# A token tower on one core: sixteen blocks written out instead of looped, block 0's chain moved ahead in the preamble, and block 1's first steps moved later in block 0

## The edit

All 16 blocks are written out. In the preamble, TensorE transposes all the table's tiles early, multiplies only three table tiles ahead of block 0's attention, and eight idle-filling matmuls are gone. ScalarE copies two table tiles before its first rounding of W1, and makes xT before x_hi for block 0. VectorE makes one low half of W1, not four, ahead of block 0's residual, normalises two of block 0's four tiles (the other two stay on ScalarE), does the subtraction of the two top logits, and puts the gates ahead of the last low halves of W1 and of W2's. GpSimd adds the bias to a second pair of table tiles after block 0's shift, and the table's stores go out in another order. TensorE waits for the low halves expert by expert in block 0 instead of for all eight ahead of it, spreads block 0's gates after chunk 3 instead of 1, and takes the steps of block 1's front one to two chunks later.

```diff
+FIRST_LATER = 3
+TAB_STORE_ORDER = (0, 4, 6, 2, 8)
         def run_blocks(body_of):
-            eng, body = body_of
-            body(0, 0)
-            body(1, 1)
-            with eng.Fori(1, blocks // 2 - 1) as j:
-                body(j * 2, 0)
-                body(j * 2 + 1, 1)
-            body(blocks - 2, 0, rows_left=False)
-            body(blocks - 1, 1, rows_left=False, front_left=False)
+            _, body = body_of
+            for b in range(blocks):
+                body(b, b % 2, rows_left=b < blocks - 2, front_left=b < blocks - 1)
...
-            for j in range(0, tab_tiles, TAB_STORE):
+            for j in TAB_STORE_ORDER:
...
             def exps(a):
-                pool.wait_ge(top_ok, a * TILES + TILES)
-                pool.tensor_tensor(top_rel[:], top[:, :, 1], top[:, :, 0], ALU.subtract).then_inc(top_rel_ok, 1)
+                if not first(a):
+                    pool.wait_ge(top_ok, a * TILES + TILES)
+                    pool.tensor_tensor(top_rel[:], top[:, :, 1], top[:, :, 0], ALU.subtract).then_inc(top_rel_ok, 1)
...
             add_bias(0)
-            add_bias(2)
             rstd_of(moments_ok, var_eps_ok, rstd_ok, 0)
             shift_of(0)
+            add_bias(2)
             exps(0)
...
             def normalise(a, par):
                 act.wait_ge(shift_ok, a + 1)
-                for t in range(TILES):
+                for t in range(TILES // 2 if first(a) else TILES):
...
             def x_high(a, par):
                 act.wait_ge(xT_psum, a + 1)
-                round_off(x_hi[:, par, :], even[:], x_hi_ok)
-                act.activation(xT[:], even[:], ACT.Copy).then_inc(xT_ok, 1)
+                if first(a):
+                    act.activation(xT[:], even[:], ACT.Copy).then_inc(xT_ok, 1)
+                    round_off(x_hi[:, par, :], even[:], x_hi_ok)
+                else:
+                    round_off(x_hi[:, par, :], even[:], x_hi_ok)
+                    act.activation(xT[:], even[:], ACT.Copy).then_inc(xT_ok, 1)
...
-            w1_high(range(0, 4))
-            tab_rows(range(0, 4))
-            w1_high(range(4, EXPERTS))
-            tab_rows(range(4, TAB_EARLY))
+            tab_rows(range(0, 2))
+            w1_high(range(0, 1))
+            tab_rows(range(2, TAB_EARLY))
+            w1_high(range(1, EXPERTS))
             normalise(0, 0)
             x_high(0, 0)
...
-                    if front_left and c == ACT_AT["q"] + first(b):
+                    if front_left and c == ACT_AT["q"] + first(b) * FIRST_LATER:
...
-                    if front_left and c == ACT_AT["k"] + first(b):
+                    if front_left and c == ACT_AT["k"] + first(b) * FIRST_LATER:
...
             att_norm(0)
-            w1_low(range(0, 4))
+            w1_low(range(0, 1))
             residual(0, 0)
             statistics(0, 0)
             await_statistics(0)
             moments(moments_ok)
             tab_late(range(TAB_EARLY, TAB_EARLY + 2))
+            dve.wait_ge(rstd_ok, 1)
+            for t in range(TILES // 2, TILES):
+                dve.tensor_scalar(xn[:, t, :], h_mid[:, 0, t, :], mean_var[:, t, 0:1], rstd[:, t:t + 1],
+                                  ALU.subtract, ALU.mult).then_inc(row_half_normed, 1)
             tab_late(range(TAB_EARLY + 2, tab_tiles))
-            w1_low(range(4, 6))
-            low(x_lo[:, 0], even[:], x_hi[:, 0], xT_ok, 1, x_lo_ok)
-            w1_low(range(6, EXPERTS))
+            w1_low(range(1, 3))
+            low(x_lo[:, 0], even[:], x_hi[:, 0], x_hi_ok, 1, x_lo_ok)
+            w1_low(range(3, 4))
             await_logits(0)
             top_two(0)
+            dve.wait_ge(top_ok, TILES)
+            dve.tensor_tensor(top_rel[:], top[:, :, 1], top[:, :, 0], ALU.subtract).then_inc(top_rel_ok, 1)
+            w1_low(range(4, 6))
+            gates(0)
+            w1_low(range(6, EXPERTS))
             low(w2_lo[:], w2_sb[:, SPLIT_CHUNKS.start:SPLIT_CHUNKS.stop:SPLIT_CHUNKS.step, :], w2_hi[:], w2_hi_ok, 1, w2_lo_ok)
-            gates(0)
...
-                    if front_left and c == DVE_AT["att0"]:
+                    if front_left and c == DVE_AT["att0"] + first(b) * (FIRST_LATER - 2):
...
-                te.wait_ge(normed, a * TILES + TILES)
+                te.wait_ge(normed, a * TILES + TILES // 2)
...
             turn(even, lambda t: xn[:, t, :], row_xT_psum)
-            keep_warm(8)
+            tab_turn(1)
+            tab_turn(2)
...
             score(0, 1)
-            tab_turn(1)
-            tab_turn(2)
             te.wait_ge(v_ok, 1)
-            tab_rows(range(0, 4))
+            tab_rows(range(0, TAB_BANKS))
             attend(0, 0)
-            tab_rows(range(4, tab_tiles))
+            tab_rows(range(TAB_BANKS, tab_tiles))
+            te.wait_ge(row_half_normed, TILES // 2)
             x_turn(0)
             logit(0)
-            te.wait_ge(w1_lo_ok, EXPERTS)
...
                     if c == 0:
                         te.wait_ge(x_lo_ok, b + 1)
+                    if first(b) and c % (CHUNKS // EXPERTS) == 0:
+                        te.wait_ge(w1_lo_ok, c * EXPERTS // CHUNKS + 1)
                     hidden(b, par, c)
...
-                    if first(b) and c == 1:
+                    if first(b) and c == ZBUFS - 1:
                         spread_first_gates()
...
-                    if front_left and c == PE_AT["q"] + first(b):
+                    if front_left and c == PE_AT["q"] + first(b) * FIRST_LATER:
                         q_turn(a, nxt)
-                    if front_left and c == PE_AT["k"] + first(b):
+                    if front_left and c == PE_AT["k"] + first(b) * FIRST_LATER:
                         k_turn(a, nxt)
```

More of the change, by code:

```diff
@@ L235, in build @@
         warmed = sem("warmed")
+        row_half_normed = sem("row_half_normed")
         cols_psum, cols_ok, b2_ok, b2_twice_ok, pool_consts = (
@@ L277, in run_blocks @@
         def run_blocks(body_of):
-            eng, body = body_of
-            body(0, 0)
-            body(1, 1)
-            with eng.Fori(1, blocks // 2 - 1) as j:
-                body(j * 2, 0)
-                body(j * 2 + 1, 1)
-            body(blocks - 2, 0, rows_left=False)
-            body(blocks - 1, 1, rows_left=False, front_left=False)
+            _, body = body_of
+            for b in range(blocks):
+                body(b, b % 2, rows_left=b < blocks - 2, front_left=b < blocks - 1)
         def first(b, n=1):
-            return isinstance(b, int) and b < n
+            return b < n
         def tab_bank(j):
@@ L763, in body @@
                         finish(b - 1, nxt)
-                    if front_left and c == DVE_AT["att0"]:
+                    if front_left and c == DVE_AT["att0"] + first(b) * (FIRST_LATER - 2):
                         att_seq(a, 0)
-                    if front_left and c == DVE_AT["att1"]:
+                    if front_left and c == DVE_AT["att1"] + first(b) * (FIRST_LATER - 2):
                         att_seq(a, 1)
-                    if front_left and c == DVE_AT["att2"]:
+                    if front_left and c == DVE_AT["att2"] + first(b) * (FIRST_LATER - 2):
                         att_norm(a)
@@ L966, in body @@
                             y_turn(b - 1, x_lo_ok, b + 1)
-                    if front_left and c == PE_AT["q"] + first(b):
+                    if front_left and c == PE_AT["q"] + first(b) * FIRST_LATER:
                         q_turn(a, nxt)
-                    if front_left and c == PE_AT["k"] + first(b):
+                    if front_left and c == PE_AT["k"] + first(b) * FIRST_LATER:
                         k_turn(a, nxt)
-                    if front_left and c == PE_AT["scores0"]:
+                    if front_left and c == PE_AT["scores0"] + first(b) * (FIRST_LATER - 1):
                         score(a, 0)
-                    if front_left and c == PE_AT["scores1"]:
+                    if front_left and c == PE_AT["scores1"] + first(b) * (FIRST_LATER - 1):
                         score(a, 1)
-                    if front_left and c == PE_AT["attended"]:
+                    if front_left and c == PE_AT["attended"] + first(b) * (FIRST_LATER - 2):
                         attend(a, nxt)
```

## The computation

```
h = pe[x]                                     # 32 x 256 token ids -> rows of a 1250 x 128 table
n = layernorm(h)
q, k, v = split(n @ W + b)                    # retention attention over 256 tokens, chunks of 2, decay 0.984375
h = h + attention(q, k, v)
x = layernorm(h)
top_p = the two largest of softmax(x @ Wg), made to sum to 1      # 8 experts
for i in range(2):                            # every expert runs, on x scaled by one gate weight
    g = gelu((x * top_p[i]) @ W1[e] + b1[e])  # 8 experts x 512 hidden
    out += sum over e of g @ W2[e], + sum of b2
h = h + out
```

## Baseline

| | |
|---|---|
| median of 3 runs | 926.27 us (926.11 to 926.40) |
| profiled execution | 926.04 us, span 924.2 us, 13187 instructions |
| TensorE (PE) busy | 894.4 us, 97% |
| VectorE (DVE) busy | 831.5 us, 90% |
| ScalarE (ACT) busy | 705.5 us, 76% |
| GpSimd (POOL) busy | 631.1 us, 68% |
| chain that ended last | PE 86%, DVE 6%, issue 4% |
| mean granted TensorE clock | 0.993 |

### Its profile

One profiled execution on the slowest core, in us unless ns is written; L12 is line 12 of the kernel. 1 busy time (PEld: TensorE's weight loads), 2 busy tenths in 40 slices (PEclk: granted clock), 3 DMA queues, 4 the chain that ended last, 5 costly groups with the idle time before them and its releaser, 6 DMA issues.

```text
span 924.2 us, 13187 instructions
## 1 busy us (share of the span) xinstructions
PE 894.4 (97%) x3502; PEld 602.0 (65%) x3502; DVE 831.5 (90%) x1261; ACT 705.5 (76%) x820; POOL 631.1 (68%) x607
## 2 busy tenths in 40 slices
PE   6679999999999999999999999999999999999998
PEld 4456666666666676665666666666666667666664
DVE  5789989999889999899989998899988999999996
ACT  2468878787877878687786888778787787887884
POOL 3448777776767877577674777668676787756755
PEclk9899999999999999999999999999999999999999
DMA  7744253543525354252543526254352535423351
GB/s 229 149 102 95 67 126 69 126 92 69 111 61 125 69 125 91 59 112 52 121 90 69 111 60 134 61 118 98 68 108 64 125 69 125 91 46 79 69 104 34
DMA packets 42964, 87.13 MB, mean 94 GB/s; under 512 B 11885, under 2 KB 22129, under 8 KB 42914
## 3 DMA queue, kind: packets, MB, share of 16 engines
q0 software_dynamic: 18752, 66.33, 35.0%
q1 hardware_dynamic: 24162, 20.30, 7.7%
HBM read 29.47 MB, written 6.82 MB: 39 GB/s over the span
## 4 chain that ended last, share of the span: by engine, by line
PE 86%; DVE 6%; issue 4%; POOL 1%; DMA 1%; ACT 1%; DVEq 0%; ACTq 0%; POOLq 0%
PE acc L888 33%; PE z L793 12%; PE z L795 12%; PE z L794 12%; PE acc L794 3%; PE acc L795 3%; DVE ring L683 3%; PE acc L793 3%; PE even L800 2%; PE odd L851 1%; DVE s_lo L595 1%; PE even L821 1%; PE odd L835 1%; DVE w_lo L595 1%; PE odd L836 1%
## 5 line engine op out<-in xcount | busy, mean ns | idle before, releaser
L494 ACT ACTIVATE ring<-ring,cols 128x1024 f32<-128x1024 f32 x512 | 572.6, 1144 | 166.6 <-DVE ring L683 166.4
L683 DVE TENSOR_TENSOR ring<-z,w_raw 128x1024 f32<-128x1024 f32 x512 | 602.1, 1214 | 53.3 <-PE z L795 21.0
L397 POOL TENSOR_TENSOR ring<-ring 128x512 f32<-128x512 f32 x320 | 443.3, 1430 | 209.3 <-ACT ring L494 127.0
L888 PE MATMUL acc<-ring,w_sb 128*128 128x512 f32 x768 | 392.1, 593 | 0.0
L793 PE MATMUL z<-x_hi,w_hi 128*128 128x512 f32 x512 | 335.7, 656 | 1.4 <-DVE w_lo L595 0.9
L795 PE MATMUL z<-x_hi,w_lo 128*128 128x512 f32 x512 | 203.1, 397 | 0.0
L794 PE MATMUL z<-x_lo,w_hi 128*128 128x512 f32 x512 | 203.0, 397 | 0.0
L888 PEld LDWEIGHTS acc<-ring,w_sb 128*128 128x128 f32 x768 | 145.1, 189 | 36.4 <-issue 2.4
L793 PEld LDWEIGHTS z<-x_hi,w_hi 128*128 128x128 f32 x512 | 97.7, 191 | 85.3 <-issue 58.7
L794 PEld LDWEIGHTS z<-x_lo,w_hi 128*128 128x128 f32 x512 | 98.0, 191 | 73.4 <-issue 69.5
L595 DVE TENSOR_TENSOR s_lo<-ring,s_hi 128x512 fp32r<-128x512 f32 x128 | 114.4, 893 | 7.8 <-ACT s_hi L462 7.8
(11 more groups left out here) (113 smaller groups left out, 562.1 us busy)
## 6 DMA issues: line engine op xcount, KB each, us to landing
ring<-ring POOLq DMA_DIRECT2D x96, 512.0 KB, 4.6
w_raw<-gate_by_token SPq DMA_DIRECT2D x15, 512.0 KB, 3.6
out_h<-w_raw SPq DMA_DIRECT2D x16, 256.0 KB, 2.3
row_q_k_v_by_id<-ring SPq DMA_DIRECT2D x5, 448.0 KB
w_raw<-in_L_ffn_W SPq DMA_DIRECT2D x1, 2048.0 KB, 8.3
rows<-row_q_k_v_by_id,ids_now POOLq DMA_INDIRECT x60, 4.1
ring<-in_L_tok_pe SPq DMA_DIRECT2D x2, 280.0 KB
row_q_k_v_by_id<-ring SPq DMA_DIRECT2D x5, 52.0 KB
```

Source lines behind the costliest of these rows:

```text
L397: pool.tensor_tensor(sum_slot(c), sum_slot(c), part_slot(c), ALU.add).then_inc(s_ok, 1)
L494: act.activation(both_slots(c), both_slots(c), ACT.Gelu, bias=b1_col[:, c:c + 1]).then_inc(g_ok, 1)
L683: dve.tensor_tensor(both_slots(c), both, gate_all[:, par], ALU.mult).then_inc(zs_ok, 1)
L888: mm = te.matmul(acc[par][:], w2_sb[:, c, :], sum_slot(c), **ends)
```

## Forecast, written ahead of the run

TensorE, 97% busy, was taken to bound the kernel. From 926.3 us, 6.5 for the start, 2 for kT waits at the loop's turns and 2 for half a disturbance were subtracted: 915.8 us, range 908 to 921.

## Measured

Change in run time: -1.5%.

The changed kernel takes 912.38 us (median of 4 runs, 911.56 to 913.34) against 926.19 us before: a ratio of 0.9851, 95% interval 0.9834 to 0.9868, or 13.8 us less. The profiled executions span 909.8 and 924.2 us.

A forecast was written before the change was run, and what follows sets the result against it.

The forecast's parts named there:

- the start: Before and early in block 0: first scaling 3.8 us earlier, VectorE's 3.27 us idle nearly gone; together about 6.5 us.
- The loop's term: At the loop's turns: without a branch, TensorE's five waits for kT go, 2 us; half a disturbance adds 2 us.
- The disturbance: One loop iteration took 112.74 us against 108.81 for the next; of these 3.9 us half was counted, 2 us.
- The other side: All sixteen blocks: fetching straight-line code brings 3.9 us disturbances in six blocks more, 23 us, ending at 941 us; slower: 0.04.

## Afterwards

### Why the prediction was right in direction and near in size, and wrong in two of its steps

**The main cause.** Writing the loop out, with nothing else changed, took the kernel from 925.78 to 917.24 us, 8.5 of the 13.8 us. At each of the loop's five turns VectorE stood behind its branch back for 1.4 and 1.8 us without an instruction to run, and TensorE came to wait for it; in the traces this makes 4.5 of the 8.5 us, and one disturbance the other 3.9. It was not the loop as such: with the whole change but the loop kept, the kernel took 924.01 us, and with eight tiny VectorE instructions added ahead of the loop, which moved where its code lies, 911.04 us. Both stands were gone then, and 25 packets on one instruction queue with them, five for each turn.

**The sum.** I forecast 10.5 us, 6.5 from the start and 4 from the loop. By the medians the start gave 4.9 us and the loop 8.5 (with 925.78 us for the kernel before, whose median was 926.19 us beside the changed kernel). That the total came near is in part luck: one term was too large and the other too small.

**The loop's term was too small.** I forecast 2 us from the loop's turns, by TensorE's waits for kT (the transposed K of the next block), and 2 us as half of a disturbance. TensorE's waits with a name were only part of a turn's price: a turn took 108.8 us and two blocks without a turn 107.9 us, so five turns cost 4.5 us. The sign was in the chain of waits, as pieces of "issue" on VectorE, and I read only TensorE's list.

**The disturbance.** The other 3.9 us belonged to one subtraction of VectorE, at 420 us, that took 4.08 us. The kernel before has, among TensorE's waits from 130 to 880 us, and in a table by stretches (length, TensorE's busy time, and so on; its granted clock is the third figure from the end):

```profile
PE acc L793 <- DVE s_lo L595: 1.6, 1, 1.6
```

```profile
423.00:426.00 3.00, 1.53 (x6) 0.97 (x7) 3.00 (x3) 0.59 (x1) 0.68 (x1) 1.00 0.34 126
426.00:430.00 4.00, 4.00 (x9) 2.31 (x8) 4.00 (x5) 4.00 (x5) 3.19 (x3) 0.57 0.00 0
```

TensorE was idle for 1.8 us from 420 to 426 us, and then its granted clock was at the lower of its two levels, 1.2 GHz, for most of four us; at a mean of 0.57 that cost about 0.43 x 4 = 1.7 us more. No such hold stands in the middle of the profile of the changed kernel, of the loop written out alone, or of the two kernels that kept the loop with other code ahead of it. That it hangs on the loop is not shown: the 13 runs of the kernel before that were timed beside it ranged from 922.70 to 928.37 us, with mean granted clocks of 0.996 to 0.989, so what disturbs it differs from run to run. I counted half of the hold's time; in the profiles all of it came back.

**The start: the step was wrong and the term too large.** I said that the first scaling sets the pace of block 0, that it would come 3.8 us earlier, and that VectorE's idle of 3.3 us would nearly go; together 6.5 us. In the changed kernel's trace the first scaling came 5.9 us earlier and the idle stayed, at 3.38 us. What sets the pace is the landing of block 1's rows, which GpSimd gathers from the table and behind which TensorE stands in its Q transpose: they came 3.55 us earlier, and with the transpose moved two chunks later VectorE had 2.3 us more of scaling done by then, 5.85 us in all against 5.8 us measured at block 2's residual, a step that VectorE takes once in each block. Two other kernels with the same code up to there gave 4.6 us, with the rows 2.7 us earlier. The first scaling does not decide: with only the loop written out it came 1.3 us later than before, the rows at the same time, and block 2 no later (123.22 for 123.23). With block 0's gates made 1.9 us later, block 2 came no later either (118.62 for 118.61 and 118.68 with the gates in place). The chunk of the transposes does: with block 1's first steps put back, the first scaling and the rows came as with the late gates, and block 2 2.6 us later. The gather used to be issued behind the gates, at 43.17 us; now it waits for the last store of the table and is issued at 39.49 us. That shortening the chain to the gates paid by this alone is read from the traces; no run shortened it by itself.

**The other side did not come.** I had named straight-line code that has to be fetched, with a disturbance of 3.9 us in each of six blocks more, as the way to 941 us. The written-out blocks fetch a little more, 0.44 + 0.25 MB against 0.18 + 0.32 MB, and each of the inner ones takes 53.97 us, with TensorE waiting for nothing from 130 to 880 us; only the jump back cost time.

**The parts do not add up by themselves.** With the loop kept, the rest of the change was worth 925.78 - 924.01 = 1.8 us; with the loop written out, 917.24 - 912.38 = 4.9 us. Most of the difference is not in the preamble, which had saved 4.6 us by block 2 with the loop kept. From block 2 to block 15 the kernel that kept the loop lost 11.2 us against the written-out blocks, and the kernel before 8.5 us: with the preamble's code on VectorE three instructions longer, a turn cost 2.0 to 2.2 us instead of 0.9, and only the hold of 3.9 us was not there.

### What to carry to other kernels

Price a loop's turn by the landmark of one step in successive blocks, with and without a turn between, and look for "issue" on each engine behind its branch, not only at the waits of the engine that bounds. If one engine stands there, moving its code by a few instructions is a one-line trial, and it can be worth as much as writing the loop out; it also means that any edit ahead of a loop can change the loop's time, so compare edits with the loop's turns looked at. Before shortening a chain, see which wait still ends last behind it: here an idle that looked like a result of late gates was the next block's rows.

### What the runs showed of the hardware that was not expected

VectorE's loop body is 366 records long. With its top at record 677 or 680 it stood twice at every turn, the second time ahead of record 684 in both; with the top at 688 it never stood. The Trainium skill, page "Runtime: NRT & Kernel Launch", section "Instruction fetch mechanics", says that each engine refills a small instruction memory in blocks of 16 KiB through a DMA queue of its own, strictly forward, that crossing a block's end is mostly hidden, and that a taken branch to code outside the window held waits for a fetch. The trace agrees on the straight code, with blocks of 53.97 us in which TensorE waited for nothing, and on the jump back, which stood for 1.4 and 1.8 us with packets and not at all without. The packets on queue q14, which run in the stands, are of about 8 KB each; those on q8 are of about 16 KB (0.18 MB / 11).

The subtraction of 4.08 us, in the kernel before, instructions in order of time:

```profile
417.14 6.54 POOL L397 TENSOR_TENSOR ring<-ring 128x512 f32<-128x512 f32 x5
...
420.16 4.08 DVE L595 TENSOR_TENSOR s_lo<-ring,s_hi 128x512 fp32r<-128x512 f32 x1
```

Its median is 0.69 us. It began among five GpSimd additions back to back and ended 0.56 us after the last of them (423.68). Each kernel has one such in its last block, of 3.67 us before and 3.40 us in the changed one. The Trainium skill, page "SBUF — State Buffer", section "Who interferes with whom", says that a VectorE instruction with two inputs in SBUF and a GpSimd instruction that reads SBUF share one read interface, and that the one that comes second waits. The times agree with that; no run here took the additions away to show it.
